# A windowed-attention layer stage, from tiles of 128 queries x 160 keys to blocks of 32 queries x 64 keys

### What does this kernel compute?

```python
def local_attention(q, k, v):
    # bq: blocks of 32 queries; bk2, bv2: that block's 32 keys and the 32 before
    bk2, bv2 = look(bk), look(bv)
    mask = (it < jb) | (it > jb + w) | (jb == -1)
    sim = einsum('bhwie,bhwje->bhwij', bq, bk2) * 8.0
    attn = softmax(where(mask, -max, sim), -1)
    return einsum('bhwij,bhwje->bhwie', attn, bv2)

for i in range(6):
    # attention of shift_tokens(x): q, k are l2-normed, scaled and rotated
    x = attn_layer(shift_tokens(x), Wqkv[i], q_scale[i], k_scale[i], Wo[i]) + x
    # layer norm, a * gelu(gate), 128 -> 2 x 341 -> 128
    x = ffn_layer(shift_tokens(x), ...) + x
```

### Which lines change?

The step becomes eight heads by 128 queries, where each block of 32 queries meets only its 64 keys. Scores are written into one pair of PSUM banks that values use too, so scores and values take turns on it; six banks go round for the rest. The mask is put into PSUM by a bf16 matmul of the identity, and the small score matmuls add to it. q is multiplied by its norm on VectorE before its transposes, as k was. Maximum, subtraction and sum are instructions over eight heads. One transpose turns two heads, whose 64 keys then lie on partitions 0 to 63 and 64 to 127; value matmuls contract over 64 partitions. For that the values are copied from PSUM by VectorE and laid by DMA (14 or 16 of 64 KB on SyncE's queue per tile) into blocks of 64 keys. Copies of transposed k go from VectorE to ScalarE, the rotation's turned part is one GpSimd instruction instead of two, and every engine has a new list of tasks.

```diff
 WIN = 32
-SPAN = WIN + P
+SPAN = 2 * WIN
+BLOCKS7 = P // WIN
 HALF = D // 2
 QK_SCALE = 8.0
-GROUP = 4
-NG = H7 // GROUP
+UNIT = 8
+NU = H7 // UNIT
 HID7 = 384
 HC7 = HID7 // P
+TABLES = 4
...
+        "rq1:0 mlpT:-2 S1:-1 T0:-1 gate:-2 V0:-1 value:-2 T1:-1 v0:0 v1:0 V1:-1 mlp:-2 x:1 out:-1 rk1:1 rk0:1 kT0:0 qT0:0 "
+        "shift:-1 qT1:0 S0:0 kT1:0 rq0:1"
...
+        "C1:-1 O0:-1 O1:-1 x:1 rk1:1 rk0:1 kT0:0 qT0:0 qT1:0 square_k:1 kT1:0 E0:0 rq0:1 rq1:1 square_q:1 mlpT:-1 C0:0 E1:0 "
+        "gate:-1"
...
+        "M0:-1 normalize:-2 D0:-1 M1:-1 squares_q:0 D1:-1 squares_k:0 straight_k:0 value:-2 v0:0 straight_q:0 mlp:-2 add_k:0 "
+        "v1:0 scale_k:0 out:-1 scale_q:0 shift:-1 moments:-1"
...
+            for n in range(TILES):
+                a = at(n)
+                if n >= WT:
+                    e.wait_ge(s["values_psum"], NU * (n - WT) + NU)
+                elif n == 0:
+                    e.wait_ge(s["first_zeroed"], 1)
+                for r in range(2):
+                    wait_read(e, ("v", r, n))
+                    v = lb.v[:, n % 2, 512 * r:512 * (r + 1)]
+                    own, before = slice(DK7 * r + WIN, DK7 * r + SPAN), slice(DK7 * r, DK7 * r + WIN)
+                    for b in range(BLOCKS7):
+                        src = v[WIN * b:WIN * (b + 1)]
+                        e.dma_start(lb.blocks[own, a, b].rearrange("p h d -> p (h d)"), src).then_inc(s[f"laid{a}"], 16)
+                        if b < BLOCKS7 - 1:
+                            e.dma_start(lb.blocks[before, a, b + 1].rearrange("p h d -> p (h d)"), src).then_inc(s[f"laid{a}"], 16)
+                if a < WT - 1:
+                    if n >= 2:
+                        e.wait_ge(s["values_psum"], NU * (n - 2) + NU)
+                    for r in range(2):
+                        e.dma_start(lb.blocks[DK7 * r:DK7 * r + WIN, a + 1, 0].rearrange("p h d -> p (h d)"),
+                                    lb.v[P - WIN:, n % 2, 512 * r:512 * (r + 1)]).then_inc(s[f"laid{a}"], 16)
...
+            def wait_pair(u, what):
+                if last_in_pair:
+                    before, w = last_in_pair.pop()
+                    e.wait_ge(s["less_max" if before == "S" else "values_read"], w + 1)
+                last_in_pair.append((what, u))
...
+                elif what == "T":
+                    u = NU * n + i
+                    e.wait_ge(s["divided"], u + 1)
+                    for t in range(UNIT // 2):
+                        mm = e.transpose(out[:, t * P:(t + 1) * P], lb.prob[:, u % 2, 2 * t:2 * t + 2].rearrange("p h k -> p (h k)"), C["ident"])
...
-                for j, odd in ((0, 0), (0, 1), (1, 0), (1, 1)):
-                    r = slice(DK7 * odd, DK7 * (odd + 1))
-                    mm = e.matmul(S(u, odd)[:, j * SPAN:(j + 1) * SPAN], lb.qT[r, 2 * g + j, n % 2],
-                                  lb.kT[r, 2 * g + j, at(n) * P:at(n) * P + SPAN], start=True, stop=True, skip_group_check=True)
...
-            def turn_probabilities(u):
-                e.wait_ge(s["divided"], u + 1)
-                if u >= 1:
-                    e.wait_ge(s["probT_ready"], u)
-                for j in range(GROUP):
-                    mm = e.transpose(ps[6][:, j * P:(j + 1) * P], lb.prob[:, u % 2, j, WIN:], C["ident"])
-                if has_before(u):
-                    for j in range(GROUP):
-                        mm = e.transpose(S(u, 0)[0:WIN, j * WIN:(j + 1) * WIN], lb.prob[0:WIN, u % 2, j, 0:WIN], C["ident"][0:WIN, 0:WIN])
...
-                for pair in range(GROUP // 2):
-                    both = [(j, bank(slot)[DK7 * (j % 2):DK7 * (j % 2 + 1), pair * P:(pair + 1) * P],
-                             slice((GROUP * g + j) * DK7, (GROUP * g + j + 1) * DK7)) for j in (2 * pair, 2 * pair + 1)]
-                    for j, out, cols in both:
-                        mm = e.matmul(out, lb.v[:, n % QK_BUFFERS, cols], lb.probT[:, u % 2, j], start=True, stop=not has_before(u),
-                                      skip_group_check=True)
-                    if has_before(u):
-                        for j, out, cols in both:
-                            mm = e.matmul(out[:, 0:WIN], lb.v[P - WIN:, (n - 1) % QK_BUFFERS, cols], lb.probTb[P - WIN:, u % 2, j],
...
+            def scores(i, n):
+                u = NU * n + i
+                if u == 0:
+                    e.wait_ge(s["constants_ready"], 2)
+                wait_pair(u, "S")
+                wait_read(e, ("kT", i, n))
+                wait_read(e, ("qT", i, n))
+                mask = lb.mask[:, min(at(n), 1)].unsqueeze(1).to_broadcast([P, UNIT // 2, SPAN])
+                for odd in range(2):
+                    e.matmul(pair[:, odd].rearrange("p (j k) -> p j k", k=SPAN), lb.ident[:], mask, start=True, stop=False, skip_group_check=True)
+                for j in range(UNIT // 2):
+                    for b in range(BLOCKS7):
+                        for odd in range(2):
+                            r = slice(DK7 * odd, DK7 * (odd + 1))
+                            keys = at(n) * P + WIN * b
+                            mm = e.matmul(pair[WIN * b:WIN * (b + 1), odd, j * SPAN:(j + 1) * SPAN],
+                                          lb.qT[r, 4 * i + j, n % 2, WIN * b:WIN * (b + 1)], lb.kT[r, 4 * i + j, keys:keys + SPAN],
                                           start=False, stop=True, skip_group_check=True)
-                mm.then_inc(s["slot_full"], 1)
-            for slot in work_of("tensor"):
-                what, i, n = slot
-                if what in LAG:
-                    {"S": scores, "T": turn_probabilities, "V": values}[what](n)
+                mm.then_inc(s["scores_psum"], 1)
...
+            def values(i, n):
+                u = NU * n + i
+                wait_pair(u, "V")
+                wait_read(e, ("T", i, n))
+                wait_laid(e, n)
+                if at(n) >= 1:
+                    wait_laid(e, n - 1)
+                for jj in range(2):
+                    for b in range(BLOCKS7):
+                        for odd in range(2):
+                            for r in range(2):
+                                h = UNIT * i + 4 * jj + 2 * r + odd
+                                rows = slice(DK7 * r, DK7 * (r + 1))
+                                mm = e.matmul(pair[DK7 * odd:DK7 * (odd + 1), r, jj * P + WIN * b:jj * P + WIN * (b + 1)],
+                                              lb.blocks[rows, at(n), b, block_place(h)[1]],
+                                              lb.probT[rows, u % 2, 2 * odd + jj, WIN * b:WIN * (b + 1)],
+                                              start=True, stop=True, skip_group_check=True)
+                mm.then_inc(s["values_psum"], 1)
...
-                k = u % (QK_BUFFERS * NG)
-                for odd in range(2):
-                    for j in range(2):
-                        i = e.activation(lb.prob[:, u % 2, 2 * j + odd], lb.scores[:, u % 2, 2 * j + odd], ACT.Exp,
-                                         bias=lb.nmx[:, k, odd, j:j + 1], scale=-1.0,
-                                         accum_out=lb.sm[:, k, 2 * j + odd:2 * j + odd + 1])
-                i.then_inc(s["prob_ready"], 1)
...
+                e.activation(lb.prob[:, u % 2], lb.scores[:, u % 2], ACT.Exp, scale=QK_SCALE).then_inc(s["prob_ready"], 1)
...
+            def scale(what, n):
+                e.wait_ge(s[f"rotated_{what}"], n + 1)
+                e.wait_ge(s[f"rnorm_ready_{what}"], n + 1)
+                qk = heads(lb.qk[:, part_of[what]])
+                e.tensor_tensor(qk, qk, lb.rn[:, n % NORM_BUFFERS, heads_of[what]].unsqueeze(2).to_broadcast([P, H7, DK7]),
+                                ALU.mult).then_inc(s[f"normed_{what}"], 1)
...
+                    e.scalar_tensor_tensor(lb.xs[:, half_], src[:, half_], lb.moments[:, 0:1], lb.rstd[:].to_broadcast([P, HALF]),
+                                           ALU.subtract, ALU.mult).then_inc(s["normed"], 1)
...
+                elif what == "v":
+                    if n >= 2:
+                        wait_laid(e, n - 2)
+                    e.tensor_copy(lb.v[:, n % 2, 512 * i:512 * (i + 1)], src[:]).then_inc(read_signal(slot), 1)
...
+                e.wait_ge(s["scores_psum"], u + 1)
+                sc = pair.rearrange("p c (j k) -> p c j k", k=SPAN)
+                mx = lb.mx[:, u % 4].rearrange("p (c j) -> p c j", c=2)
+                e.tensor_reduce(mx, sc, AX_X, ALU.max).then_inc(s["max_ready"], 1)
+                e.wait_ge(s["max_ready"], u + 1)
                 if u >= 2:
                     e.wait_ge(s["prob_ready"], u - 1)
-                mask = late["band_masks"][:, min(at(n), 1) * SPAN:(min(at(n), 1) + 1) * SPAN]
-                for odd in range(2):
-                    for j in range(2):
-                        h = GROUP * g + 2 * j + odd
-                        i = e.tensor_tensor_reduce(lb.scores[:, u % 2, 2 * j + odd], S(u, odd)[:, j * SPAN:(j + 1) * SPAN], mask,
```

(45 more changed lines are left out.)

355 lines of the change are left out of this document (147 added, 208 removed).

### Where does the old version spend its time?

How to read it: one execution, slowest core, us unless ns; L and a number is a source line. 1 busy time by engine, 2 the same in 40 slices (tenths; PEclk the granted TensorE clock), 3 DMA queues, 4 the chain that set the end, 5 groups by cost and what they waited for, 6 DMA issues and landing times. The chain is left out here.

```text
span 889.5 us, 13822 instructions; the slowest of 8 cores (866.9 to 889.5 us)
## 1 busy us (share of the span) xinstructions
PE 733.8 (82%) x4635; PEld 459.6 (52%) x4644; DVE 589.7 (66%) x1552; ACT 527.2 (59%) x1420; POOL 392.6 (44%) x339
## 2 busy tenths in 40 slices
PE   5388987999998965788978897888888888888885
PEld 1144453455556623455655565556555655465564
DVE  5854436765443545688787878787878787878752
ACT  2321233767881223577876787678767876787670
POOL 2252012221102046677558655765576557655601
PEclk9689899999999986798997899789978997899795
DMA  8031001510100043000020003000300000000000
GB/s 244 0 110 66 0 1 47 180 45 19 34 1 1 1 138 122 0 2 1 1 98 34 1 1 126 7 1 1 131 1 1 1 1 1 1 1 1 1 1 10
DMA packets 5494, 31.94 MB, mean 36 GB/s; under 512 B 1264, under 2 KB 2288, under 8 KB 4272
## 3 DMA queue, kind: packets, MB, share of 16 engines
q1 hardware_dynamic: 5424, 31.05, 10.6%
HBM read 27.31 MB, written 0.20 MB: 31 GB/s over the span
## 5 line engine op out<-in xcount | busy, mean ns | idle before, releaser
L1709 POOL TENSOR_TENSOR lay_turned<-lay_raw,lay_table 128x512 f32<-128x512 f32 x72 | 109.9, 1548 | 125.9 <-ACT lay_raw L1865 125.9
L1754 PE MATMUL banks<-lay_weights,lay_xT 128*128 128x512 f32 x216 | 135.6, 750 | 11.1 <-ACT lay_raw L1865 10.4
L1887 ACT ACTIVATE lay_prob<-lay_minus_scores,lay_minus_max 128x160 f32<-128x160 f32 x288 | 119.3, 419 | 6.5 <-DVE lay_minus_max L2001 6.3
L2039 POOL TENSOR_TENSOR lay_rnorm<-lay_norm,constants_sb 128x16 f32<-128x16 f32 x36 | 107.0, 2971 | 3.0
L2001 DVE CUSTOM_DVE_ANT_0 lay_minus_scores<-banks,late_sb,lay_minus_scale 128x160 f32<-128x160 f32 x288 | 92.8, 376 | 4.7 <-PE banks L1801 4.7
L2013 DVE TENSOR_TENSOR lay_prob<-lay_prob,lay_rsum 128x640 f32<-128x640 f32 x72 | 81.0, 1125 | 2.5
L99 POOL TENSOR_SCALAR norm_veps<-norm_moments 128x2 f32<-128x2 f32 x20 | 4.5, 225 | 149.0 <-DVE norm_moments L528 124.8
L1754 PEld LDWEIGHTS banks<-lay_weights,lay_xT 128*128 128x128 f32 x216 | 45.5, 239 | 46.4 <-issue 23.6
L1763 PE MATMUL banks<-constants_sb,lay_qk 128*128 128x128 f32 x288 | 50.1, 315 | 17.4 <-POOL lay_qk L1716 15.4
L1831 PE MATMUL banks<-lay_probT,lay_v 128*64 128x128 f32 x576 | 64.0, 319 | 0.2 <-issue 0.2
L1801 PE MATMUL banks<-lay_kT,lay_qT 64*128 64x160 f32 x576 | 60.6, 330 | 2.1 <-DVE lay_kT L1652 1.6
(11 more groups left out here) (331 smaller groups left out, 1653.0 us busy)
## 6 DMA issues: line engine op xcount, KB each, us to landing
lay_weights<-layers SPq DMA_DIRECT2D x6, 2820.0 KB, 11.1
weights_later_sb<-weights_later SPq DMA_DIRECT2D x1, 3787.5 KB, 14.4
att_qk<-att_rotated SPq DMA_DIRECT2D x54, 64.0 KB, 2.0
weights_sb<-weights SPq DMA_DIRECT2D x1, 2636.5 KB, 15.6
early_sb<-early SPq DMA_DIRECT2D x1, 1592.0 KB, 19.4
late_sb<-late SPq DMA_DIRECT2D x1, 672.0 KB, 5.6
weights_sb<-weights SPq DMA_DIRECT2D x1, 617.0 KB, 7.7
x_all<-L_attn_x SPq DMA_DIRECT2D x1, 256.0 KB, 3.7
```

What stands on the lines that cost most here:

```text
L1709: e.tensor_tensor(part[:, :, to], src[:, :, of], sin, ALU.mult).then_inc(s[f"turned_ready_{what}"], 1)
L1754: mm = e.matmul(out[:], lb.xT[:, at(n) * P:(at(n) + 1) * P], W(n, "qkv")[:, 512 * c:512 * (c + 1)], start=True, stop=True)
L1887: i = e.activation(lb.prob[:, u % 2, 2 * j + odd], lb.scores[:, u % 2, 2 * j + odd], ACT.Exp, bias=lb.nmx[:, k, odd, j:j + 1], scale=-1.0, ...
L2039: e.tensor_tensor(lb.rn[:, k, h], lb.norm2[:, k, h], half.to_broadcast([P, H7]), ALU.pow).then_inc(s[f"rnorm_ready_{what}"], 1)
```

### How fast was the old version?

| | before |
|---|---|
| time, median of 2 runs | 891.37 us (890.99 to 891.75) |
| span of the profiled execution, slowest core | 889.5 us (others from 866.9) |
| PE (TensorE matmul) busy | 733.8 us, 82% |
| DVE (VectorE) busy | 589.7 us, 66% |
| ACT (ScalarE) busy | 527.2 us, 59% |
| POOL (GpSimd) busy | 392.6 us, 44% |
| mean granted TensorE clock, die 0 / die 1 | 0.876 / 0.906 |

### What did the forecast say?

TensorE mostly sets the layers: its work rises from 24.2 to 30.6 us a tile, gaps shrink to about 2, so 3.7 us more over 18 tiles is 67 us, less a tenth for overlap; 950 us predicted, range 865 to 1005.

### What happened to the run time?

Change in run time: -11.3%.

The kernel after took 788.2 and 793.8 us (median 791.01) against 891.37 us: 0.887 of the time before, with a 95% interval of 0.874 to 0.901. The forecast was 950 us, slower; the change made the kernel faster by 100 us. In some executions single cores are granted a lower clock, whatever the kernel, so the times compared here leave out those in which a whole die fell behind, and beside each time of an experiment stands the span of its fastest core.

A forecast was written before the change was run, and what follows sets the result against it.

The forecast's parts named there:

- 256 small records a tile: TensorE's attention: scores and values become 64 small f32 matmuls each, in two records apiece, 14.8 us a tile.
- the price of what was left of the transposes: TensorE's attention: half of the transposes remain, at 1.2 us a tile.
- a small record was priced at 58 ns: Score and value matmuls on TensorE: spacing read from 0.23 us for 4 alternating between two column groups; 14.8 us a tile.
- a tenth was taken off: TensorE's array: a little overlap allowed, since heads and blocks lie in eight row and column groups.
- the 67 us of extra time: Whole layers: 3.7 us more a tile, times 18, from TensorE's added work less its smaller gaps.
- The attention of the kernel before was put at 10.0 us a tile: TensorE before: scores 3.2, transposes 2.4, keys before 0.8, values 2.4 and values before 1.2 us a tile.
- 6.4 more were forecast: TensorE's work a tile: attention from 10.0 to 16.4 us, all its work from 24.2 to 30.6 us.
- both other engines fall well below TensorE: VectorE and ScalarE in the layers: fewer, wider exponentials, maxima and divisions leave both well under TensorE's load.
- the gaps shrink from 4.7 to 2 us: TensorE's idle time a tile: falls to about 2 us, making a tile 32.6 us.
- the lighter softmax is hidden but for the gaps: VectorE's and ScalarE's softmax work in the layers is hidden behind TensorE afterwards; only TensorE's gaps gain.
- The other side named in the forecast: Matmuls in eight groups start about 30 ns apart: records 7.7 us, tile 27 us, about 857 us; faster by over 2%: 0.30.
- The laying of values by DMA: DMA of values into blocks in the layers: has tiles of slack, so no time was added for it.

### Why was the prediction wrong?

The main cause: TensorE's attention work fell from 219.0 to 121.6 us, because small matmuls that use different row and column groups of the array run side by side. The same kernel with the same matmuls ordered so that neighbours share one group took 885.7 us instead of 796, where the kernel before took 890 to 906; its TensorE had 63 us more work than before. With the values alone ordered so, which gives TensorE about the work of before (746.8 us against 733.8), it took 861 to 865 us. A second cause of about the same size is the softmax over eight heads at once: with it by head again, and the packed matmuls kept, the kernel took 851 to 853 us. Neither brings the gain alone.

Point by point:

- That attention would be split into 256 small records a tile was right, and nearly so the price of what was left of the transposes: 1.2 us a tile forecast, 25.4 / 18 = 1.4 measured. The masks came to 16.2 / 18 = 0.9 us, not 0.4.
- The step that failed: a small record was priced at 58 ns, 14.8 us a tile. The records of scores and values cost (34.3 + 45.7) / 18 = 4.4 us a tile, 17 ns each. The 58 ns came from a series of only four records between matmuls of another shape, and counted them as if all of it were per record. A series of eight of the same took 0.35 us instead of 0.23: 28 to 30 ns a record and about 0.12 us for the series. That is two column groups in turn; a series of 64 in two groups also gave 28 ns, one group 50 ns, four groups 16.6. For overlap in the array a tenth was taken off, and off the 67 us of extra time only, not off the records; the overlap was worth a factor of three on each record.
- The attention of the kernel before was put at 10.0 us a tile. Its groups add up to 219.0 / 18 = 12.2 us. The forecast added pieces read at full clock, while the layers were granted 0.89 on average, and took own values as one series of eight records (0.59 us) where a step with keys before has two of four (0.37 us each). So even with the records rightly priced the forecast would have missed 2 us a tile of the gain.
- So TensorE's work went down by 5.3 us a tile (24.7 to 19.4), where 6.4 more were forecast. The price of the small records decided the sign of the forecast.
- Forecast: both other engines fall well below TensorE, and the gaps shrink from 4.7 to 2 us. ScalarE did fall (14.2 us a tile). VectorE did not: it works 19.8 us a tile, TensorE 19.4. Its maxima and divisions got lighter, but multiplying q by its norm and copying the values were added, and no term of the forecast held them. The gaps were 4.2 us before and 4.6 after: TensorE waits 44.8 us for normalized q and k and 28.6 us for divided probabilities, and 7.9 instead of 54 us for the layer norm. With TensorE's work back at 24.3 us a tile, by ordering the values alone, the gaps shrank to 2.4 us, which is the case that the forecast had in mind.
- Forecast: the lighter softmax is hidden but for the gaps. Once TensorE is light it is not: it is worth 56 to 61 us there, a part of them by TensorE's clock (0.85 in the layers on the fastest core with the softmax by head, 0.95 without). With TensorE's work near that of before (861 to 865 us) all of the change but the packing bought 29 to 40 us, which is about what the smaller gaps give (1.8 us in 18 tiles). How much of that is the softmax and how much the new task lists, the other copies or the shorter wait for the layer norm is not shown. The layer norm's other form of instruction (scalar_tensor_tensor for tensor_scalar) is not in it: put alone into the kernel before, it left the instructions at 1178 and 1174 ns, the wait at 54.7 us and the time where it was (ratio 1.005, 0.995 to 1.016).
- In the kernel before three engines were 73 to 85% busy and passed work to each other in fixed lists. There 18 us less TensorE work in its values (5.9 us less of all its busy time, at a slightly lower clock) gave at most 4 us. That the lists turn a saving on one engine into waiting for the next is argued from this; no run shows it by itself.
- The other side named in the forecast, 857 us if records come 30 ns apart, had the right mechanism and stopped halfway: 17 ns a record, 12.2 us of attention before instead of 10.0, and a softmax that counts.
- The laying of values by DMA was rightly left out of the sum: no wait of TensorE in the layers ended on it.
- The clock is no separate cause in TensorE's busy time. The 216 projection records took 30 us less (135.6 to 105.6, mean 750 to 614 ns). In the kernel before some of them came right behind the wait for the layer norm, at half clock: four took 3.33 us at 625 us, where four took 1.98 at 610. Other groups took more, and outside attention TensorE's busy time ended as it was (733.8 - 219.0 = 514.8 before, 636.9 - 121.6 = 515.3 after).

### What carries over to other kernels?

Take the price of a small matmul from a long series in the order that the new kernel will use, and ask which row and column groups its neighbours use: the same value records cost 50 ns or 17 by their order alone. From a short series between other shapes, subtract what the series costs as such; two series of different length give both numbers. Add up what the change puts on the engine that comes next, too: here VectorE ended level with TensorE. Where several engines are 75 to 85% busy, do not write off what an engine behind the busiest one gains: taken out of the new kernel, either of the two savings here cost 53 to 67 us of some 95. And when one instruction is changed alone, look first whether it got shorter, and read its waits on more than the slowest core: with the layer norm's new form TensorE waited 35.8 us for it on the slowest core, granted a clock of 0.824, and 54.7 on the fastest, where the kernel before had 54.0.

### What did the runs show of the hardware?

- Value records (64 rows, 64 columns of weights, 32 columns moved, f32) cost 50 ns in one group (3.23 us for 64), 28 in two column groups, 16.6 in four groups; score records (64 rows, 32 columns of weights, 64 moved) 37 ns in one group (2.34 us for 64) and 12.3 in eight (0.79 us for 64, in the kernel with exponentials by head).
- The Trainium skill, "TensorEngine Tiling (Array Packing)", Instruction Overhead, gives each matmul about 60 cycles of overhead and advises against splitting a dimension that is already small. At the full clock of 2.4 GHz 60 cycles are 25 ns, an estimate from that page; the series of 64 above came at 12.3 and 16.6 ns, weight load included, so in packed series that overhead is at least partly shared and the measurement decides.
- The granted clock can fall with hardly a gap ahead of it. In the kernel with small matmuls in one group TensorE was busy without a pause from 521.8 to 525 us at full clock, and from 526.6 to 530 us, busy all the time, it was granted 0.52, about the lower of its two levels (1.2 of 2.4 GHz):

```profile
521.80:525.00 3.20, 3.20 (x65) 3.17 (x64) 1.08 (x1) 0.00 (x0) 3.20 (x2) 1.00 0.23 56
525.00:526.50 1.50, 1.02 (x9) 0.85 (x8) 0.52 (x2) 0.60 (x1) 0.80 (x1) 0.99 0.44 109
526.60:530.00 3.40, 3.40 (x18) 3.40 (x18) 2.54 (x3) 0.54 (x2) 0.00 (x0) 0.52 0.28 71
```

  (length, TensorE's busy us, its weight loads', the other engines', then granted clock.) Between the two lie 0.48 us of idle time. What came before the fall was 3.2 us of small matmuls that used a quarter of the array at a time. The output projection that followed took 3.51 us for 16 records at that clock, 1.95 in the kernel after at the full one. That is not the whole condition: in the kernel with only the values in one group the same 3.2 us of values, the same pause (0.47 us) and the same projection stand from 569.3 us on, and the projection ran at full clock (1.95 us). What made the difference is open.
- The layer norm's two instructions on 64 columns took 1144 and 1181 ns on average as tensor_scalar in the kernel before, 1178 and 1174 ns as scalar_tensor_tensor in the same kernel, and 805 and 273 ns in that form in the kernel after. So the form is not what made them shorter. What ran beside them differs. The kernel before with the new form:

```profile
411.90 2.48 POOL L1709 TENSOR_TENSOR lay_turned<-lay_raw,lay_table 128x512 f32<-128x512 f32 x2
411.97 1.28 DVE L1945 SCALAR_TENSOR_TENSOR lay_x_shifted<-lay_x_mlp,lay_moments,lay_rstd 128x64 f32<-128x64 f32 x1 [0.70 <-POOL lay_rstd L2056]
413.17 1.29 DVE L1945 SCALAR_TENSOR_TENSOR lay_x_shifted<-lay_x_shifted,lay_moments,lay_rstd 128x64 f32<-128x64 f32 x1
```

  and the kernel after:

```profile
538.86 2.36 POOL L2018 TENSOR_TENSOR lay_turned<-lay_raw,lay_table 128x1024 f32<-128x1024 f32 x1
...
540.78 0.52 DVE L1920 SCALAR_TENSOR_TENSOR lay_x_shifted<-lay_x_mlp,lay_moments,lay_rstd 128x64 f32<-128x64 f32 x1
541.23 0.27 DVE L1920 SCALAR_TENSOR_TENSOR lay_x_shifted<-lay_x_shifted,lay_moments,lay_rstd 128x64 f32<-128x64 f32 x1
```

  Beside GpSimd's tensor_tensor each took about 1.25 us; the one that began as GpSimd's ended (541.22 us) took 0.27. No run moves GpSimd's instruction alone, so that it holds VectorE up is read from these rows and not shown by an experiment.
